# Four conv layers on one core: the order of GpSimd's bottom-ring transfers and shifted-row loads

### What is the reference?

```python
def _L1_conv_ref(x, W1, b1, Wred, bred, Wspan, bspan, W2, b2, Weca):
    xs = x.reshape(B * C, 1, H, W)
    f = mish(conv2d(xs, W1, b1))                  # conv1: 4 features per channel
    top, bot = (f[:, :, :H2], f[:, :, H2:])
    ker = conv2d(relu(conv2d(bot, Wred, bred)), Wspan, bspan)
    patches = ...                                 # 3 x 3 patches of top
    top_inv = (patches * ker[:, None]).sum(axis=2)
    shuffled = concatenate([ti, roll(bo, -1, axis=1)], axis=3)
    out = mish(conv2d(shuffled.reshape(B, 4 * C, H, W), W2, b2))   # conv2
    pooled = out.mean(axis=(2, 3))
    gate = sigmoid(...)                           # of each channel and its two neighbours
    return x * gate[:, :, None, None]
# layer 0: a circular 3 x 3 convolution; layer 2: 1 x 1, leaky relu, min-max scaling
# layer 3: gates rows by the sign of a dot product with the other half's row sum
```

### What was edited?

In each turn, GpSimd now issues the transfers of the step before into the bottom ring first and the loads of the next step's shifted rows second. Turns 0 and 11, which have only one of the two, are as they were; so are the additions to `acc`, which follow both. The number and the sizes of the transfers and all the waits are the same.

```diff
             def features(t, i, n):
                 load_r(i, 0)
                 for d in range(STEPS + 1):
+                    if d > 0:
+                        near_bottom(i, d - 1)
                     if d + 1 < STEPS:
                         load_r(i, d + 1)
-                    if d > 0:
-                        near_bottom(i, d - 1)
                     if t is not None and d in ADD_STEPS:
                         for k in ADD_STEPS[d]:
                             add_up(t, k)
```

### What does the profiler show before the change?

How to read it: one execution, slowest core, us unless ns; L and a number is a source line. 1 busy time by engine, 2 the same in 40 slices (tenths; PEclk the granted TensorE clock), 3 DMA queues, 4 the chain that set the end, 5 groups by cost and what they waited for, 6 DMA issues and landing times.

```text
span 5352.1 us, 174570 instructions
## 1 busy us (share of the span) xinstructions
PE 4527.1 (85%) x78352; PEld 1748.1 (33%) x78352; DVE 2492.8 (47%) x4434; ACT 2081.6 (39%) x2465; POOL 2539.4 (47%) x4107
## 2 busy tenths in 40 slices
PE   4888979889798897989889798897988979888894
PEld 1332323333233332333323233332333323333231
DVE  1236353462634636454463544626345264453626
ACT  2334344342443434444333443424434344443432
POOL 3617356182552726437173461725527264371731
PEclk7999989999898998989989899998988989899896
DMA  4837648375583756848377483755837568474761
GB/s 120 182 97 185 191 120 200 110 174 163 139 209 98 170 151 160 219 99 195 110 178 189 119 211 107 169 161 138 212 94 163 159 159 212 97 181 118 181 170 32
DMA packets 592614, 821.64 MB, mean 154 GB/s; under 512 B 146752, under 2 KB 477312, under 8 KB 591872
## 3 DMA queue, kind: packets, MB, share of 16 engines
q0 software_dynamic: 222720, 471.08, 37.9%
q1 hardware_dynamic: 369152, 339.40, 22.8%
HBM read 400.40 MB, written 134.78 MB: 100 GB/s over the span
## 4 chain that ended last, share of the span: by engine, by line
PE 64%; DMA 7%; POOL 6%; SPq 6%; DVE 6%; issue 6%; ACT 5%; ACTq 0%; POOLq 0%; DVEq 0%
PE psum L499 23%; PE psum L452 16%; PE psum L616 8%; PE psum L425 8%; POOL rt L350 4%; PE psum L627 4%; SPq L312 3%; DMA near_b<-fb 3%; PE psum L437 3%; DMA normalised<-near_t 2%; POOL near_b L362 2%; ACT xt L720 1%; ACT near_t L789 1%; SPq L272 1%; DMA rt<-normalised 1%
## 5 line engine op out<-in xcount | busy, mean ns | idle before, releaser
L350 POOL DMA_DIRECT2D rt<-normalised x2688 | 1530.8, 574 | 499.9 <-DMA normalised<-near_t 267.8
L452 PE MATMUL psum<-ft,wab 32*32 32x512 f32 x33792 | 1612.4, 600 | 157.1 <-issue 102.5
L499 PE MATMUL psum<-near_t,w 128*32 128x512 f32 x5760 | 1461.9, 612 | 32.3 <-ACT psum L704 15.9
L499 PE MATMUL psum<-near_b,w 128*32 128x512 f32 x5664 | 1462.1, 613 | 6.7 <-issue 6.6
L425 PE MATMUL psum<-rt,w 30*32 30x512 f32 x11264 | 1025.8, 636 | 213.0 <-DMA rt<-normalised 160.8
L362 POOL DMA_DIRECT2D near_b<-fb x1056 | 579.8, 573 | 985.7 <-PE psum L499 941.6
L452 PEld LDWEIGHTS psum<-ft,wab 32*32 32x32 f32 x33792 | 711.8, 105 | 657.6 <-issue 526.3
L843 DVE TENSOR_TENSOR qt<-psum,qt 128x2048 f32<-128x2048 f32 (+1 forms) x176 | 385.9, 2192 | 872.7 <-PE psum L452 840.1
L848 DVE TENSOR_TENSOR ti<-psum,qt 128x2048 f32<-128x2048 f32 (+1 forms) x176 | 386.3, 2195 | 826.4 <-PE psum L452 698.1
L680 ACT ACTIVATE ft<-psum,bcol 128x1024 f32<-128x1024 f32 (+1 forms) x352 | 378.8, 1076 | 857.0 <-PE psum L425 857.0
L627 PE MATMUL psum<-xt,wls 128*128 128x512 f32 x1024 | 621.9, 717 | 95.3 <-ACT yt L739 61.9
(11 more groups left out here) (122 smaller groups left out, 3736.0 us busy)
## 6 DMA issues: line engine op xcount, KB each, us to landing
rt<-normalised POOLq DMA_DIRECT2D x2688, 120.7 KB, 4.9
near_b<-fb POOLq DMA_DIRECT2D x1056, 128.0 KB
near_t<-ti SPq DMA_DIRECT2D x1040, 128.0 KB
xt<-x_dram SPq DMA_DIRECT2D x512, 128.0 KB
normalised<-near_t SPq DMA_DIRECT2D x496, 129.0 KB, 2.9
out_dram<-xt SPq DMA_DIRECT2D x496, 128.0 KB
out_dram<-xt SPq DMA_DIRECT2D x16, 112.0 KB
normalised<-near_t SPq DMA_DIRECT2D x16, 96.8 KB, 2.4
```

What stands on the lines that cost most here:

```text
L350: pool.dma_start(rt[32 * g:32 * g + 30, 2 * (t % 2) + s % 2, half, 0:GROUPS * PAD - 2], bass.AP(src.tensor, src.offset, [[ROW_N, 10], [1, ...
L452: done = nc.tensor.matmul(psum[32 * c:32 * c + 32, 4 + g, 0:SIDE * n], wab[32 * g:32 * g + 32, int(n == 1), part, dx, :], ft[t % 2][32 * g ...
L499: last = nc.tensor.matmul(bank[rows:rows + 32, :], w2[:, kind, tap, :], ring[:, at:at + 2, dx:dx + SIDE], start=(k == 0), stop=(k == TAPS ...
```

### What were the times without the change?

| | before |
|---|---|
| median of 3 runs | 5370.52 us (5360.73 to 5371.78) |
| profiled execution: own time, span | 5353.91 us, 5352.1 us |
| granted TensorE clock, mean | 0.922 |
| TensorE busy | 4527.1 us (85%) |
| VectorE, ScalarE, GpSimd busy | 47%, 39%, 47% |
| chain that ended last | PE 64%, DMA 7%, POOL 6%, SPq 6%, DVE 6%, issue 6%, ACT 5% |
| TensorE idle before conv1 (L425) | 213.0 us, of which 160.8 for the loads of `rt` |

### Did it help?

The kernel now needs 7.8% more time.

| | before | after |
|---|---|---|
| median (range, runs) | 5371.15 us (5360.73 to 5378.75, 4) | 5788.82 us (5776.66 to 5796.64, 4) |
| profiled execution: own time, span | 5353.91, 5352.1 us | 5796.64, 5794.8 us |
| granted TensorE clock, mean | 0.922 | 0.893 |
| TensorE busy, and span less busy | 4527.1, 825.0 us | 4618.1, 1176.7 us |

The changed kernel takes 1.0777 of the time (95% interval 1.0749 to 1.0805), 418 us more by the medians. Between the two profiled spans the difference is 442.7 us: 351.7 us in which TensorE does nothing and 91.0 us more busy time for the same 78352 matmuls.

The account below looks back on a forecast made before the run. TensorE, 85% busy, has the most work, and late GpSimd issues stall it. Stalls of 331 us less 40 us for shorter waits: 5370.5 + 290 gives 5660 us, range 5540 to 5750, chance of slower 0.95.

Parts of the forecast that it names:

- the mechanism of the odd turns: GpSimd's loads, behind the last ring transfer's wait for conv2 in turns 3, 5, 7 and 9, come late and stall TensorE.
- The sum of the prediction: TensorE stalls over all images: 15 x 9 + 16 x (4 + 5 + 3) + 4 for the first image = 331 us.
- Turn 3, acc: In step 3 of 15 images the last three additions to acc slide behind 16 loads; their matmul waits 9 us.
- Turns 5 and 7: Loads behind the ring's wait come late for conv1 of the next step: 4 and 5 us in 16 images.
- Turn 9: Built like steps 5 and 7 but with half the loads: a stall of 3 us in 16 images.
- The 40 us taken off for shorter waits elsewhere: Waits on ScalarE and VectorE that TensorE no longer meets after each stall, and ring data landing earlier: 40 us less.
- The way to "not slower": Slot freed earlier, loads in time; earlier ring data ends 54.3 us of TensorE's waits: 5316 us; faster 0.03, within 0.02.

### Why was the prediction wrong?

The prediction said slower, 5660 us with a range of 5540 to 5750, and the kernel took 5788.82 us: the direction and the mechanism of the odd turns held, the size fell short by 129 us.

The main cause of the measured 418 us is that GpSimd runs one queue in order. In odd turns from 3 on the last transfer into the bottom ring waits for a conv2 unit that TensorE finishes in part 1 of the same turn; in the changed kernel it stood there for 10 to 22 us. What stands behind that transfer is late. Before, this was nothing urgent, save in turn 3. Now it is the loads of the next step's rows, and in turn 3 the additions to `acc` behind them. In the profile TensorE waits 129.2 us for `acc` and 264 us more in front of conv1 (290.0 from 25.9). With the waits of the running turn, of odd and even turns, taken out from in front of the loads, the other ring transfers still ahead of them, the kernel took 5410.97 us, so 378 us less.

In "DMA: Bandwidth & Descriptors", in "Anatomy of one DMA — SWDGE (gpsimd) path", the Trainium skill says that DMA engines do not wait on semaphores: "any semaphore wait happens on the issuing sequencer before dispatch". The trace agrees: in turn 3 of one image the wait shows as 10.24 us of GpSimd idle in front of the transfer, and the 16 loads behind it are issued from 0.53 us after the transfer's own start.

The sum of the prediction had 331 us of stalls less 40 us of shorter waits, 291 us, all of it idle time. Between the two profiled spans it was 442.7 us: 351.7 us of idle time and 91.0 us of busy time. Point by point:

- **Turn 3, acc: held.** Forecast: the three additions slide behind the 16 loads, 9 us in 15 images, 135 us. Measured: 8.6 us, 15 times, 129.2 us. With the new order in turn 3 alone the kernel took 138 us more; with the additions put first in the changed kernel it took 100 us less. In the first image, which has no additions, conv1 waited 3.1 us for its loads, where the forecast was 4.
- **Turns 5 and 7: held.** Forecast 4 and 5 us in 16 images, 64 and 80 us. Measured 77.6 and 76.9 us in all, so 4.9 and 4.8 us each.
- **The failed step: the sum had no term for the clock.** It priced each stall as idle time alone. The profile has 91.0 us of additional busy time for the same matmuls, and a mean granted clock of 0.893 after 0.922. The rows of both kernels follow below.
- **Turn 9: mis-sized.** Forecast 3 us, 48 us in all, because that step has half the loads. Measured 93.9 us, 5.9 us each. Conv1 of step 10 needs two loads first. In the fourth image the first of them, issued at 1367.88, landed after 3.6 us, the second, issued at 1368.44, after 8.0, at 1376.43, and conv1 started at 1376.64. Over the 16 images the second load took 8.2 us to land (median), where the sum had 4.9 us, the median of the whole kernel before. The input of the next image is loaded at that time (SyncE issued six of its transfers from 1368.42 on). In 6 of 16 images 2.1 us also passed between the ring's transfer and the first load, as they did in turn 5; no row says what that gap is.
- **The 40 us taken off for shorter waits elsewhere: net 29.** The new stalls make 129.2 + 3.1 + 77.6 + 76.9 + 93.9 = 380.7 us, and the idle time grew by 351.7 us. TensorE's 54.3 us of waits for ScalarE's bottom features went, but 30 us came back in front of conv1 of step 2, mostly as waits for VectorE.

The profiles' 442.7 us are 152 us above the sum's 291: 91 are the clock's, 46 those of turn 9, 14 those of turn 5, 11 the smaller amount taken off, and the other terms were 10 us too large. The medians differ by 25 us less than the profiled spans (418 us), so the forecast fell short by 129 us and not by 152.

Stretches of the changed kernel, columns as the view has them (from:to, length, busy us of each engine, granted clock, DMA share, GB/s), right behind the stalls on `acc` and before conv1 of steps 6, 8 and 10:

```profile
1235.00:1245.00 10.00, 9.91 (x172) 4.30 (x187) 2.73 (x3) 2.23 (x3) 2.28 (x4) 0.83 0.33 72
...
1279.70:1291.00 11.30, 11.30 (x247) 5.39 (x254) 2.29 (x1) 6.45 (x11) 7.55 (x15) 0.86 0.77 162
1328.20:1349.00 20.80, 20.80 (x371) 9.51 (x372) 4.59 (x2) 7.19 (x7) 13.83 (x26) 0.86 1.03 275
1376.60:1388.00 11.40, 11.36 (x219) 5.30 (x220) 2.29 (x1) 2.76 (x5) 1.51 (x3) 0.77 0.57 178
```

and the same places of the kernel before:

```profile
1149.00:1159.00 10.00, 10.00 (x222) 4.43 (x222) 4.45 (x10) 3.88 (x6) 10.00 (x18) 1.00 0.91 185
...
1188.10:1199.40 11.30, 10.72 (x242) 5.02 (x254) 3.77 (x6) 7.95 (x14) 9.92 (x18) 1.00 1.07 196
1235.20:1254.00 18.80, 17.89 (x366) 7.91 (x338) 4.58 (x2) 6.97 (x7) 13.97 (x26) 1.00 1.07 297
1276.50:1288.00 11.50, 10.36 (x217) 4.11 (x208) 4.84 (x3) 3.54 (x6) 2.16 (x4) 1.00 0.62 189
```

The granted clock is 1.00 at all four places before, 0.77 to 0.86 after, each time with TensorE idle for 4.5 to 8.6 us just ahead of the stretch. A mean of 0.77 to 0.86 is a part of the stretch at the lower of the two levels, 1.2 GHz, and the rest at 2.4. In the 10 us behind the wait on `acc` TensorE ran 172 matmuls instead of 222. The images together say the same. In the 10 us from the start of conv1 of steps 6, 8 and 10 the mean clock of the 16 images is 0.79, 0.77 and 0.80, and behind the 15 waits on `acc` 0.81; it is 1.00 at all these places before. With the new order in turn 3 alone it is 0.78 behind `acc` and 1.00 at the three starts of conv1; with the new order in turns 5, 7 and 9 alone it is 1.00 behind `acc` and 0.78, 0.76 and 0.81 at the three. So the lower clock follows the stalls. That all of the 91 us are its cost is argued, as no run holds the clock. In "TensorE: Matmul & The Clock Gate", Part 1, the Trainium skill says that the array's clock is halved when the engine has been idle and comes back with activity. By that rule such stalls cost more than their length, and these rows agree.

- **The way to "not slower": half true, too small.** It said that earlier ring data would end TensorE's 54.3 us of waits for ScalarE's bottom features. They did end. With the new order in turns 1 and 2 alone, where no slot is waited for, they fell to 3.9 us, but the kernel gained just 16 us (ratio 0.9964, interval 0.9945 to 0.9984), as 29 us came back as waits for VectorE and 14 us as waits of the span convolutions with no releaser in the profile. The loads did not land in time in the odd turns.
- **What the prediction did not look at: even turns.** It took only turns 3, 5, 7 and 9 to matter. With the new order in turns 1, 2, 4, 6 and 8 alone the kernel took 130 us more: there, too, the last ring transfers wait (8.5 us in turn 6). This loss does not add to the others: 138 us with turn 3 alone, 216 with turns 5, 7 and 9, and 130 with the rest make 484 us, where all together cost 418. How the even turns' order costs TensorE time, and which share of the 418 us they carry, stays open.

### What carries over to other kernels?

Before two groups of DMA issues on one in-order queue change places, list for each the latest semaphore that it waits for, and when what stands behind it is needed: a few us of issue time in front of the loads of every turn cost at most 41 us here, the waits on the consumer of the same turn 378. Put what waits for the running turn last, and what the next turn needs first; if the order must change, change it only in the turns where nothing waits (here turns 1 and 2, for a gain of 16 us). Price a new TensorE stall at its length plus the slower clock behind it, and use the landing time of the busy stretch, not the median of the whole kernel.

### What was not expected of the hardware?

- TensorE's busy time for the same instructions rose by 91 us, a quarter of the additional idle time (351.7 us). With the new order in turn 3 alone it rose from 4527.1 to 4576.4 us, with the new order in turns 5, 7 and 9 alone to 4570.3 us.
- Two loads of the same size, issued by GpSimd 0.56 us apart, landed after 3.6 and 8.0 us; SyncE began to issue six transfers of 128 KB each at the same moment (1368.44 and 1368.42). In "DMA: Bandwidth & Descriptors", "Issuing engines are not separate DMA queues", the Trainium skill says that DMAs from all issuing engines run on the same 16 DMA engines and interleave; the rows fit that, though no run takes SyncE's transfers away.
- A burst of loads from GpSimd did not by itself delay VectorE's input. With the new order in turns 5, 7 and 9 alone, 32 loads went out in a row twice per image, and VectorE's waits for SyncE's input loads were 33.6 us, less than the 71.4 us before. With the ring's waiting transfers behind the loads and the others in front, without any burst of 32, they were 155.4 us. What sets them was not found.
